# Engine orders of a graph-attention step changed: score rows split before the epsilon, apply before exp of z, low halves before the gate product on GpSimd

### What is the reference?

```python
def gat(feat_in, adj, W, b, w_src, w_dst, H_w, H_b):      # layers 0, 2, 3
    h = jnp.einsum('bnd,ade->bane', feat_in, W)
    th = jnp.tanh(h)
    attn_src = jnp.einsum('bane,aeo->bano', th, w_src)
    attn_dst = jnp.einsum('bane,aeo->bano', th, w_dst)
    attn = attn_src + jnp.swapaxes(attn_dst, 2, 3)
    attn = jnp.where(attn >= 0, attn, 0.2 * attn)
    attn = jnp.where(~adj[:, None], -999.0, attn)
    attn = jax.nn.softmax(attn, axis=-1)
    feat_out = jnp.einsum('banm,bame->bane', attn, h) + b
    feat_out = jax.nn.elu(jnp.swapaxes(feat_out, 1, 2).reshape(feat_in.shape))
    gate = jax.nn.sigmoid(feat_in @ H_w.T + H_b)
    return gate * feat_out + (1.0 - gate) * feat_in
x = _layernorm(x + gat(x, adj, ...))                      # x: (32, 256, 384)
x = _layernorm(x + masked_attention(x, ..., adj))
x = _layernorm(x + gat(x, adj, ...))
x = _layernorm(x + gat(x, adj, ...))
```

### What was edited?

Seven edits of order, and one small product that changes engine. On PE, head 5 is summed after two gate parts instead of before them. On ACT, the exponential of z runs after the score exponentials and the apply of the layernorm, and the scaling of the gate runs after the split of the graph ahead; ACT writes the column of D times 64 of `h_sb`, which POOL wrote. On DVE, the divide goes ahead of the masks of head 3, the split of the score rows and the placing of the maximum go ahead of the epsilon, and the masks of head 6 and the weighing of the first half go ahead of the elu. On POOL, the gated values go ahead of the elu difference, and both low halves ahead of the gate product. A semaphore `d_ready` is added, and the constant `w_scale_col` goes.

```diff
@@ -822,10 +822,10 @@
                     if exists(n):
                         relative_scores(n)
                     sum_head(g, 4)
-                    sum_head(g, 5)
                     if exists(n):
                         gate_part(n, 1, 0)
                         gate_part(n, 1, 1)
+                    sum_head(g, 5)
                     broadcast_pair(g, 4)
                     if exists(ahead):
                         pe.wait_ge(gd_ready.sem, gd_ready.at(n))
@@ -1246,10 +1246,14 @@
                     nc.scalar.activation(minus_d[:, g.p], sd_ps[:, :, 2 * HEADS:3 * HEADS], ACT.Copy)\
                         .then_inc(minus_d_ready.sem, 1)
                     nc.scalar.activation(above[:, :, :], sd_ps[:, :, 0:HEADS], ACT.Relu).then_inc(above_ready.sem, 1)
-                    nc.scalar.activation(D[:, :, :], sd_ps[:, :, HEADS:2 * HEADS], ACT.Exp, scale=0.2)
+                    nc.scalar.activation(D[:, :, :], sd_ps[:, :, HEADS:2 * HEADS], ACT.Exp, scale=0.2)\
+                        .then_inc(d_ready.sem, 1)
                     nc.scalar.activation(G[:, :, :], sd_ps[:, :, HEADS:2 * HEADS], ACT.Exp, scale=0.8)
                     act.wait_ge(above_ready.sem, above_ready.at(g))
+                    act.wait_ge(d_ready.sem, d_ready.at(g))
                     nc.scalar.activation(b_node[:, g.p], above[:, :, :], ACT.Exp, scale=-0.8).then_inc(gd_ready.sem, 1)
+                    nc.scalar.activation(h_sb[:, :, :, E:EV], D[:, :, :].rearrange("p t (h o) -> p t h o", o=1), ACT.Copy,
+                                         scale=WSCALE).then_inc(scaled_d_ready.sem, 1)
 
                 def negate_adj(g):
 
@@ -1260,6 +1264,7 @@
                 def keep_vals_hi(g):
 
                     act.wait_ge(v_scaled.sem, v_scaled.at(g))
+                    act.wait_ge(scaled_d_ready.sem, scaled_d_ready.at(g))
                     nc.scalar.activation(vals[g.p][:, 0, :, :, 0:EV], h_sb[:, :, :, :], ACT.Copy)\
                         .then_inc(vals_hi.sem, 1)
 
@@ -1320,22 +1325,21 @@
                             negate_adj(n)
                     if done:
                         squares_on_scalar(older)
-                    if is_gat(b):
-                        exp_z(b)
                     if exists(n):
                         exp_gd(n)
                     if exists(b) and is_att(b):
                         normalise_apply(b)
                     elif is_gat(b) and is_gat(older):
                         normalise_apply(older)
-                    if exists(n):
-                        gate_scale(g)
+                    if is_gat(b):
+                        exp_z(b)
                     if not exists(n):
                         exp_end(0)
                         exp_end(1)
                     if exists(ahead):
                         split_hi(ahead)
                     if exists(n):
+                        gate_scale(g)
                         gate_tanh(n)
                         keep_vals_hi(n)
                     if exists(n):
@@ -1616,30 +1620,28 @@
                     weights(g, 2)
                     if is_gat(b):
                         invert_sums(b)
+                        gat_divide(b)
                     weights(g, 3)
-                    if is_gat(b):
-                        gat_divide(b)
                     done = b if exists(b) and is_att(b) else older if is_gat(b) and is_gat(older) else None
                     if done and not by_scalar(done):
                         normalise_rows(done)
                     if exists(n):
                         max_targets(n)
+                        split_sd(n)
+                        place_max(n)
                     if done:
                         add_eps(done)
                     weights(g, 4)
-                    if exists(n):
-                        split_sd(n)
-                        place_max(n)
                     if done:
                         normalise_shift(done)
                     weights(g, 5)
+                    weights(g, 6)
+                    weigh_half(g, 0)
                     if is_gat(b):
                         elu(b)
-                    weigh_half(g, 0)
-                    weights(g, 6)
-                    weights(g, 7)
                     if exists(ahead):
                         split_lo(ahead)
+                    weights(g, 7)
                     weights(g, 8)
                     weights(g, 9)
                     weights(g, 10)
@@ -2000,8 +2001,6 @@
                     pool.wait_ge(gd_ready.sem, gd_ready.at(g))
                     pool.wait_ge(h_sb_ready.sem, h_sb_ready.at(g))
                     d = D[:, :, :].rearrange("p t (h o) -> p t h o", o=1)
-                    nc.gpsimd.tensor_tensor(h_sb[:, :, :, E:EV], d, w_scale_col[:, :, :, :], ALU.mult)\
-                        .then_inc(scaled_d_ready.sem, 1)
                     nc.gpsimd.tensor_tensor(h_sb[:, :, :, 0:E], h_sb[:, :, :, 0:E],
                                             d.to_broadcast([P, NT, HEADS, E]), ALU.mult).then_inc(v_scaled.sem, 1)
 
@@ -2044,16 +2043,14 @@
                         normalise_rstd(older)
                     if exists(n):
                         scale_values(n)
+                        gate_values(n)
                     if is_gat(b):
                         elu_difference(b)
-                    if exists(n):
-                        gate_values(n)
-                    if is_gat(b):
-                        apply_gate(b)
                     if exists(n):
                         keep_vals_lo(n)
                         keep_gvals_lo(n)
                     if is_gat(b):
+                        apply_gate(b)
                         add_back(b)
                     split_ahead_lo(pool, g)
 
```

More of the change, by code:

```diff
@@ L142, in residual_graph_layers @@
         att_bias = sb("att_bias", [P, C])
-        w_scale_col = sb("w_scale_col", [P, NT, HEADS, 1])
         minus_one = sb("minus_one", [P, NT])
@@ L377, in residual_graph_layers @@
         above_ready = Signal(sem("above_ready"), B, GATS)
+        d_ready = Signal(sem("d_ready"), B, GATS)
         v_scaled = Signal(sem("v_scaled"), B, GATS)
@@ L1961, in _ @@
                 nc.gpsimd.memset(max_mat[:, :, :], 0.0)
-                nc.gpsimd.memset(w_scale_col[:, :, :, :], WSCALE)
                 nc.gpsimd.memset(minus_half[:, :], -0.5)
```

### What does the profiler show before the change?

One profiled execution on the slowest core, in us unless ns is written; L12 is line 12 of the kernel. 1 busy time (PEld: TensorE's weight loads), 2 busy tenths in 40 slices (PEclk: granted clock), 3 DMA queues, 4 the chain that ended last, 5 costly groups with the idle time before them and its releaser, 6 DMA issues.

```text
span 360.8 us, 8305 instructions; the slowest of 8 cores (357.0 to 360.8 us)
## 1 busy us (share of the span) xinstructions
PE 297.9 (83%) x3206; PEld 224.5 (62%) x3206; DVE 286.0 (79%) x724; ACT 219.5 (61%) x405; POOL 197.0 (55%) x170
## 2 busy tenths in 40 slices
PE   5878989797988889989897987998989898985550
PEld 4646767586757567876565665776767676763440
DVE  0734989798887797777967687797979797979996
ACT  2465777872637767775577455588686868684202
POOL 4338768889511650320204209397949494949761
PEclk9999999998989999999999999999999999998555
DMA  7495040010100000000000000000000000000002
GB/s 162 119 259 167 4 117 18 13 55 6 62 2 2 1 3 2 2 0 2 3 2 1 2 0 2 3 0 2 2 3 1 3 2 0 2 35 12 29 16 87
DMA packets 9270, 10.81 MB, mean 30 GB/s; under 512 B 2954, under 2 KB 9104, under 8 KB 9232
## 3 DMA queue, kind: packets, MB, share of 16 engines
q1 hardware_dynamic: 8128, 8.72, 8.5%
q10 hardware_dynamic: 1104, 1.57, 1.7%
HBM read 8.72 MB, written 1.57 MB: 29 GB/s over the span
## 4 chain that ended last, share of the span: by engine, by line
PE 32%; DVE 21%; ACT 17%; issue 15%; POOL 12%; DMA 2%; POOLq 0%; DVEq 0%; SPq 0%; ACTq 0%
DVE buf_a L1560 7%; PE ps_h L867 4%; POOL buf_d L1977 4%; POOL buf_b L2026 3%; PE ps_t L264 3%; POOL buf_b L2019 3%; PE ps_t L725 3%; PE ps_h L749 2%; PE ps_b L927 2%; ACT passed L310 2%; PE ps_o L790 2%; DMA x<-in_x 2%; DVE probsT L1683 2%; PE ps_h L256 2%; PE ps_o L780 2%
## 5 line engine op out<-in xcount | busy, mean ns | idle before, releaser
L1560 DVE SCALAR_TENSOR_TENSOR buf_a<-ps_b,minus_d,maskT 128x256 f16<-128x256 f32 x288 | 118.8, 471 | 3.8 <-PE ps_b L763 3.3
L790 PE MATMUL ps_o<-buf_b,buf_a 128*128 128x66 f16 x1152 | 59.0, 198 | 8.7 <-DVE buf_a L1560 7.6
L790 PEld LDWEIGHTS ps_o<-buf_b,buf_a 128*128 128x128 f16 x1152 | 52.3, 100 | 17.2 <-DVE buf_a L1560 11.3
L328 POOL TENSOR_TENSOR rstd<-var_eps,minus_half 128x2 f32<-128x2 f32 x15 | 10.7, 716 | 68.8 <-DVE var_eps L323 54.5
L551 POOL TENSOR_TENSOR w_lo<-w_stage,w_hi 128x384 f16<-128x384 f32 x24 | 24.1, 1032 | 20.9 <-ACT w_stage L542 20.9
L256 PE MATMUL ps_h<-w_hi,x_hi 128*128 128x384 f16 x96 | 31.8, 332 | 3.6 <-DVE x_lo L1530 2.4
L257 PE MATMUL ps_h<-w_lo,x_hi 128*128 128x384 f16 x96 | 31.7, 330 | 0.0
L258 PE MATMUL ps_h<-w_hi,x_lo 128*128 128x384 f16 x96 | 31.7, 330 | 0.0
L763 PE MATMUL ps_b<-s_parts,pick 128*128 128x256 f16 x144 | 28.1, 278 | 1.8 <-DVE buf_a L1560 1.8
L1977 POOL TENSOR_TENSOR buf_d<-buf_d,x_plus 128x768 f32<-128x768 f32 x11 | 19.9, 1809 | 16.0 <-DVE buf_d L1599 16.0
L780 PE MATMUL ps_o<-buf_b,neg_adj 128*128 128x198 f16 x192 | 23.1, 267 | 6.0 <-POOL buf_b L2026 3.1
(11 more groups left out here) (163 smaller groups left out, 831.5 us busy)
## 6 DMA issues: line engine op xcount, KB each, us to landing
out_x<-x SPq DMA_DIRECT2D x8, 192.0 KB, 1.9
x<-in_x SPq DMA_DIRECT2D x3, 384.0 KB, 6.8
w_stage<-in_L_gnn_W SPq DMA_DIRECT2D x2, 576.0 KB, 3.9
w_stage<-in_L_gnn_H_w SPq DMA_DIRECT2D x2, 576.0 KB, 4.0
w_stage<-in_L_gnn_W ACTq DMA_DIRECT2D x3, 192.0 KB, 6.5
w_stage<-in_L_gnn_H_w ACTq DMA_DIRECT2D x1, 576.0 KB, 10.2
w_stage<-in_L_gnn_Wq SPq DMA_DIRECT2D x1, 576.0 KB, 5.0
w_stage<-in_L_gnn_Wk SPq DMA_DIRECT2D x1, 576.0 KB, 9.0
```

The costliest lines, as they stand in the source:

```text
L790: last = nc.tensor.matmul(sums[:, t, h % HALF].rearrange("p r e -> p (r e)"), w_att[:, h % NW, m, t * P:(t + 1) * P], vals[g.p][:, r, m, h ...
L1560: last = nc.vector.scalar_tensor_tensor(w_att[:, h % NW, m], ps_b[:, h // 2 % 2, h % 2 * N:(h % 2 + 1) * N], minus_d[:, g.p, m, h:h + 1], ...
```

### How fast was the old version?

| What | Value |
|---|---|
| Time, median of 3 (lowest to highest) | 362.77 us (361.33 to 363.05) |
| Profiled execution, its own time | 362.56 us |
| Its span on the slowest core | 360.8 us (cores 357.0 to 360.8) |
| PE busy | 297.9 us, 83% |
| DVE busy | 286.0 us, 79% |
| ACT busy | 219.5 us, 61% |
| POOL busy | 197.0 us, 55% |
| Granted PE clock, mean of the slowest core | 0.95 of full speed |

### What was predicted before the run?

The prediction took a repeating chain of waits, 18.03 us per step, as the bound, closing on PE at about 17.35 us after the change. Sum: 362.8 - 4.5 + 2.3 = 360.6 us; predicted 360.5, range 357.0 to 364.0.

### Did it help?

Slower: a run takes 3.8% more time than it did.

The changed kernel takes 375.94 us (median of 4, 375.26 to 377.44) against 362.35 us for the kernel before (median of 4, 361.33 to 363.05): 1.038 times as long, with a 95% interval of 1.034 to 1.042. The profiled execution took 375.95 us; its cores span 365.7 to 374.2 us, where those of before span 357.0 to 360.8 us.

The account below looks back on a forecast made before the run.

Parts of the forecast that it names:

- The score product runs about 1 us earlier: On PE, score rows no longer wait for epsilon and head 4's masks, removing 0.96 us idle: product about 1 us earlier.
- POOL leaves the ring: On POOL, the elu difference (1.81 us) and gate product leave the stretch ahead of the low halves, taking POOL off the chain.
- The masks of head 7 come 0.9 us later, and the ring closes on PE at 17.35 us: DVE's elu and 0.95 us split precede these masks; PE waits before projecting the graph ahead; round about 17.35 us, 0.7 less.
- Strongest way to the other side: the late masks eat the gain, only the end loses, 365 us: Head 7's late masks cancel the score product's gain; round stays 18 us, total 365 us; slower by over 0.5%: chance 0.20.
- One step of layer 0 and a part of another gain like the others: Layer 0's one and a part steps count among some six and a half steps gaining 0.7 us each, 4.5 us together.
- The end step loses 2.3 us: In the last step, ACT's exponential of z, behind the apply, ends about 342.6; DVE's elu stood at 340.28: about 2.3 us lost.

### Why was the prediction wrong?

Forecast were 360.5 us, 357.0 to 364.0, and a gain; measured were 375.94 us against 362.35.

The main cause of the measured outcome: on DVE the elu and the split of the graph ahead now stand directly ahead of the masks of head 7, and the elu, lengthened to 1.80 us by POOL's gated product beside it, makes PE idle 1.98 us for those masks in each round. After that idle the clock granted to PE falls from 2.4 to 1.2 GHz, in two of the five rounds of layers 2 and 3 on the two fastest cores and in three or four on the others, and the matmuls that follow take 0.32 us in place of 0.16. A round is one turn of the ring, the chain of waits from one graph's score exponentials to the next graph's. With the gap filled by useless matmuls alone the kernel took 366.99 us; with the masks of head 7 put ahead of split and elu alone, 365.89 us; with POOL's product moved off the elu alone, 364.82 us.

- *The score product runs about 1 us earlier.* Right. On core 6, from ACT's copy of the values (at 286.89) to the score product (at 292.40) it is 5.51 us, where it was 6.50 us (278.70 to 285.20).
- *POOL leaves the ring.* Right: no POOL piece is left in the chain of waits of a round.
- *The masks of head 7 come 0.9 us later, and the ring closes on PE at 17.35 us.* Right in mechanism, wrong in size: this is the first step that failed. The elu was taken at its 0.94 us of before. It had been short there because POOL did little beside it; moved beside POOL's product of 1.52 us it took 1.80 us. The masks were done 12.3 us after the start of ACT's copy of the values, against 10.8 us before: 1.5 us later. The ring took 18.09 us at full clock, no shorter than the 18.03 us of before. With POOL's gated product put back behind its elu difference the elu took 0.95 us and the ring 17.58 to 17.78 us, so this term is about half of the 0.74 us by which the ring missed 17.35; what makes up the rest was not tried.
- *Strongest way to the other side: the late masks eat the gain, only the end loses, 365 us.* The ring did stay at 18 us at full clock, but this too missed the larger part. Every term took PE at full clock, and this step cost the most: 8.95 of the 13.6 us came back with the gap filled. The idle was moved from one place, 0.96 us ahead of the score product, to another and doubled, right ahead of a dozen matmuls of 384 columns; at half clock these stretch the round by 1.66 us (19.75 - 18.09). On core 6 that is four rounds of five, and a like loss in layer 0 (a step at a mean clock of 0.91 that took 19.70 us, 18.48 before).
- *One step of layer 0 and a part of another gain like the others.* Wrong. The second step, where its clock stayed full, took 18.20 us against 18.48; the first took 18.31 us against 17.31, on every core, and the same 18.31 us in each of the four kernels of the experiments. By the trace the scaling of the gate on ACT, moved out of an idle stretch to behind the split, pushes ACT's later work back; it was not put back alone.
- *The end step loses 2.3 us.* Right. DVE idled 2.20 us for the exponential of z; with the masks of head 7 first in both kernels, putting the exponential back gave 2.11 us. The stretch after the last score exponentials grew by 2.6 us: the wait for POOL's reciprocal root (0.99 us) and a longer elu in the step came on top, and the last divide, 4.09 us before and 1.47 us after on the slowest core of each, gave part of it back.

The Trainium skill, GPSIMD Engine Reference, Specifications, lists GpSimd's SBUF interfaces as shared with VectorE, with contention for VectorE instructions that have two SBUF inputs. The trace agrees: elu and divide read two tensors from SBUF and took 1.80 us and, in the last step of before, 4.09 us beside POOL, while the masks, whose first input lies in PSUM, kept about 0.47 us each in both kernels.

What stays open: why the clock fell after four of five equal idles on core 6 and after two of five on core 0, and why, with the masks of head 7 first, it fell in one round on two of eight cores, where no idle was longer than 0.68 us; with POOL's product moved or the gap filled it fell in none of the forty rounds of the eight cores, as in the kernel before. Of the 4.5 us between the kernel with the gap filled (366.99) and the one before (362.51), the end step accounts for 2.1 to 2.6 and the first step of layer 0 for 1.0; the stretch from the last score exponentials of layer 0 to the first of layer 2 took 122.2 us on the quickest core with the gap filled and 120.2 before, and what lengthens it was not isolated (small gains elsewhere make up the difference).

### What carries over to other kernels?

An instruction moved on one engine takes new neighbours on the others: cost it by what will run beside it, not by its mean in the old place. Here one POOL product beside an elu made 0.94 us into 1.80. When an order is changed, ask what PE waits for in the new one and how long that idle is in one piece: with 1.98 us in place of 0.96, the rounds in which the clock fell were 1.66 us longer than those in which it did not, in the matmuls behind the idle. A piece of work that moves out of an idle stretch of its engine is no longer free: here 1.0 us more in the first step of layer 0 came with the move of a gate scaling of 0.84 us on ACT, though that move was not tried alone. And where one function serves both the steady steps and the last one, read the last step on its own: a wait that is hidden in a round may stand bare at the end.

### What did the runs show of the hardware?

- The granted clock fell from full (2.4 GHz) to half (1.2 GHz) within a microsecond of PE's return from an idle of 1.98 us in a stretch where PE was otherwise near full, and was back about 3.5 us later (on core 6 matmuls of 384 columns stand 0.32 us apart from 299.9 to 303.5, and 0.16 us apart behind that). With 14 small matmuls of 1.69 us in the gap it did not fall in any of the five rounds on any core; with an idle of 1.39 us neither. The Trainium skill, TensorE: Matmul & The Clock Gate, Part 1, says that the clock is gated between 1.2 and 2.4 GHz by how busy PE has been; the trace agrees, with matmul distances of 0.32 and 0.16 us.
- A DVE instruction with two SBUF inputs, the elu, began 0.53 us after the start of a POOL product of 1.52 us. It ended 0.81 us after that product's end (297.53 against 296.72), hardly sooner than if it had waited for it: alone it takes 0.95 us.
- Fourteen extra matmuls per step made the changed kernel 8.95 us faster.
